# Weight fusion in f32, a root on ScalarE, two-row maxima, sums scaled on ScalarE and a new order of every queue in an attention-plus-experts block

### What is the reference?

```python
xn = layernorm(x)
# attention; in x @ w_qkv the first and last 32 rows of the contraction are rounded to f16
q, k, v = split(mixed_matmul(xn, w_qkv), 3)
y = softmax((q / sqrt(128)) @ k.T) @ v
att = y @ out_w.T + out_b
# experts: top 2 of 8 by xn @ router_w.T + router_b, gates by softmax of the two
for e in range(8):
    a, b = xin @ W[e], xin @ V[e]          # xin: rows of xn routed to e, W and V 128x256
    ffn[tok] += (a * silu(b)) @ W_out[e] * gate
out = x + att + ffn
```

### Which lines change?

The query/key and value/output weights are turned and multiplied in f32 (the f16-rounded bands are written back into the f32 weights first), in place of f16 high and low halves made partly on GpSimd. For the first 1024 tokens the root of the variance is taken on ScalarE (with its reciprocal on VectorE), and VectorE and ScalarE normalise two tiles each of every 512; GpSimd keeps the power and the other tokens. The negated maxima go through two-column matmuls into two rows, which are copied over a masked copy of the query that ScalarE makes itself; the 512-column masked product on TensorE is gone. The sums of all rounds but the last are scaled on ScalarE; VectorE only takes the reciprocal. GpSimd takes two more low halves in round 2 and one more in round 3. The order of every engine's queue is new.

```diff
+POOL_KB = ((0, 3, 6), (0, 3, 6), (0, 2, 3, 5, 6), (0, 2, 4, 6), (0, 3, 6), (0, 3, 6), (0, 3, 6), (0, 3, 6))
+
+DVE_NORM = ((0, 0), (1, 0))
+ACT_NORM = ((0, 1), (1, 1))
+POOL_NORM = tuple((g, h) for g in range(8) for h in range(2) if (g, h) not in DVE_NORM + ACT_NORM)
...
-            def masked_query(g):
-                act.wait_ge(qq_ps, g + 1)
-                act.activation(qq[:, g % 2, :], psX[:, 0, :], ACT.Copy).then_inc(qq_s, 1)
+            def query_band(g):
+                act.wait_ge(q_hi, g + 1)
+                if g >= 2:
+                    act.wait_ge(s_ps, (g - 1) * KB)
+                act.activation(qq[:, g % 2, :], qT[:, HI, cols(g)], ACT.Copy, scale=mid[:, 0:1]).then_inc(qq_mid, 1)
+
+            def max_rows(g):
+                act.wait_ge(rows_ps, g + 1)
+                act.wait_ge(qq_mid, g + 1)
+                act.activation(qq[0:2, g % 2, :], psX[0:2, 0, :], ACT.Copy).then_inc(qq_s, 1)
...
-            act.preload_act_table(ACT.Exp)
+            act.preload_act_table(ACT.Sqrt)
...
+            def root_of(u):
+                n = stat_tiles(u)
+                act.wait_ge(mv_s, u + 1)
+                act.wait_ge(zeroed, 1)
+                act.activation(std[:, n], mv[:, n, 1], ACT.Sqrt, bias=eps[:, 0:1]).then_inc(std_s, 1)
...
+            def scale_out(g, s):
+                t = g * G + s
+                act.wait_ge(inv_s, t + 1)
+                if s == 0:
+                    act.wait_ge(xg_out[g // 2], 16)
+                act.activation(attn[:, t, :], sum_bank(t)[:, 0:D], ACT.Copy, scale=inv_sum[:, t % 2:t % 2 + 1]
+                               ).then_inc(o_act, 1)
+
+            def weights_rounded():
                 act.wait_ge(qkv_s, 16)
-                act.activation(w_hl[:, HI, :], qkv_in, ACT.Copy, scale=W_SCALE).then_inc(small_hi, 1)
-
...
+            def band_rounded():
+                act.wait_ge(w_f16_s, 1)
+                act.activation(qkv_in[3 * LOW:P], w_f16[3 * LOW:P], ACT.Copy).then_inc(band_s, 1)
...
-                act.activation(wT, psS[:, 2, 0:3 * D].bitcast(F16).rearrange("p (s c) -> p s c", s=2), ACT.Copy
-                               ).then_inc(wT_s, 1)
-
-            def fused_high():
-                act.wait_ge(fused_ps, 1)
-                act.activation(fused[:, HI, :], psO[:, 0:2 * D], ACT.Copy, scale=1.0 / W_SCALE).then_inc(fused_s, 1)
-
-            weights_high(); out_weights_high(); router_weights_high(); turned_high(0); weights_turned()
-            turned_high(1); fused_high(); turned_high(2); query_high(0); turned_high(3); query_high(1)
...
+                act.activation(wT, psS[:, 2, 0:3 * D], ACT.Copy).then_inc(wT_s, 1)
+
+            def fused_high(c):
+                act.wait_ge(fused_ps[c], 1)
+                act.activation(fused[:, HI, c * D:(c + 1) * D], fused_bank(c)[:, 0:D], ACT.Copy, scale=W_SCALE
+                               ).then_inc(fused_hi[c], 1)
+
...
+            weights_rounded(); band_rounded(); router_weights_high(); root_of(0); weights_turned()
+            fused_high(0); fused_high(1); normalise(0, 1); root_of(1); exp_table(); turned_high(0)
+            normalise(1, 1); turned_high(1); query_high(0); query_band(0); query_high(1); query_band(1)
+            turned_high(2); turned_high(3); max_rows(0); exps(0, 0); exps(0, 1); exps(0, 2); exps(0, 3)
+            exps(0, 4); turned_high(4); query_high(2); exps(0, 5); exps(0, 6); turned_high(5); query_band(2)
...
+            def inverse_of(u):
+                n = stat_tiles(u)
+                dve.wait_ge(std_s, u + 1)
+                dve.reciprocal(rstd[:, n], std[:, n]).then_inc(rstd_dve, 1)
+                dve.wait_ge(rstd_dve, u + 1)
+                dve.scalar_tensor_tensor(out=shift[:, n], in0=mv[:, n, 0], scalar=-1.0, in1=rstd[:, n], op0=ALU.mult,
+                                         op1=ALU.mult).then_inc(shift_s, 1)
...
-            def scale_out(g, s):
+            def inverse_sum(g, s):
                 t = g * G + s
                 dve.wait_ge(pv_ps, t + 1)
-                sums = sum_bank(t)
-                dve.reciprocal(inv_sum[:, t % 2:t % 2 + 1], sums[:, D:D + 1]).then_inc(inv_s, 1)
+                dve.reciprocal(inv_sum[:, t % 2:t % 2 + 1], sum_bank(t)[:, D:D + 1]).then_inc(inv_s, 1)
+
+            def finish(g, s):
+                t = g * G + s
+                inverse_sum(g, s)
                 if s == 0:
                     dve.wait_ge(xg_out[g // 2], 16)
                 dve.wait_ge(inv_s, t + 1)
-                if g >= FUSED_G:
-                    dve.wait_ge(sum_in[g], 16)
-                    dve.scalar_tensor_tensor(out=attn[:, t, :], in0=sums[:, 0:D], scalar=inv_sum[:, t % 2:t % 2 + 1],
-                                             in1=x_sb[:, t, :], op0=ALU.mult, op1=ALU.add).then_inc(o_done, 1)
-                else:
-                    dve.tensor_scalar(attn[:, t, :], sums[:, 0:D], inv_sum[:, t % 2:t % 2 + 1], None,
-                                      ALU.mult).then_inc(o_done, 1)
+                dve.wait_ge(sum_in[g], 16)
+                dve.scalar_tensor_tensor(out=attn[:, t, :], in0=sum_bank(t)[:, 0:D], scalar=inv_sum[:, t % 2:t % 2 + 1],
+                                         in1=x_sb[:, t, :], op0=ALU.mult, op1=ALU.add).then_inc(o_dve, 1)
...
-            dve.tensor_scalar(ident_mid[:], ident16[:], mid[:, 0:1], None, ALU.mult).then_inc(consts, 1)
-            stats_of(0); stats_of(1); normalise(0); stats_of(2); turned_low(0); stats_of(3); fused_low()
-            stats_of(4); fused_band(); turned_low(1); fold_bias(); turned_low(2); turned_low(3); max_of(0, 0)
-            max_of(0, 1); turned_low(4); max_of(0, 2); turned_low(5); max_of(0, 3); turned_low(6)
-            max_columns(0); turned_low(7); router_scores(0); query_low(0); query_low(1); router_scores(1)
...
+            stats_of(0); moments_of(0); stats_of(1); stats_of(2); inverse_of(0); moments_of(1)
+            normalise(0, 0); fused_low(0); fused_band(0); router_weights_low(); stats_of(3); inverse_of(1)
+            fused_low(1); normalise(1, 0); turned_low(0); stats_of(4); moments_of(2); turned_low(1)
+            stats_of(5); router_scores(0); router_scores(1); max_of(0, 0); max_of(0, 1); max_of(0, 2)
+            max_of(0, 3); turned_low(2); max_columns(0); moments_of(3); router_scores(2); query_low(0)
+            query_low(1); stats_of(6); turned_low(3); max_of(1, 0); router_scores(3); stats_of(7)
...
-            def weights_up():
-                pool.wait_ge(qkv_s, 16)
-                pool.tensor_scalar(qkv_up, qkv_in, W_SCALE, 0.0, ALU.mult, ALU.add).then_inc(small_up, 1)
-
...
+            def band_rounded():
+                pool.wait_ge(w_f16_s, 1)
+                pool.tensor_copy(qkv_in[0:LOW], w_f16[0:LOW]).then_inc(band_s, 1)
...
+            def fuse_values(bank):
+                pe.wait_ge(wT_s, 1)
+                pe.wait_ge(small_in, 32)
+                mm(bank[:, 0:D], wT[:, 2 * D:3 * D], owT_in, True, True).then_inc(fused_ps[1], 1)
...
-            def masked_query(g):
+            def max_rows(g):
                 pe.wait_ge(max_lo, g + 1)
-                pe.wait_ge(consts, 2)
-                mm(psX[:, 0, :], ident_mid[:], qT[:, HI, cols(g)], True, False)
                 for t in range(G):
-                    ins = mm(psX[:, 0, t * P:(t + 1) * P], max_cols[:, t, :], ident16[:], False, t == G - 1)
-                ins.then_inc(qq_ps, 1)
+                    ins = mm(psX[0:2, 0, t * P:(t + 1) * P], max_cols[:, t, :], ident16[:], True, True)
+                ins.then_inc(rows_ps, 1)
             def scores(g, k):
                 n = g * KB + k
...
             def turn_weights():
                 pe.wait_ge(consts_i, 6)
-                pe.wait_ge(small_hi, 1)
-                pe.wait_ge(band_lo, 1)
-                bank = psS[:, 2, 0:3 * D].bitcast(F16)
-                for s in (HI, LO):
-                    for w in range(3):
-                        ins = pe.transpose(bank[:, (3 * s + w) * D:(3 * s + w + 1) * D], w_hl[:, s, w * D:(w + 1) * D],
-                                           ident16[:])
+                pe.wait_ge(band_s, 2)
+                for w in range(3):
+                    ins = pe.transpose(psS[:, 2, w * D:(w + 1) * D], qkv_in[:, w * D:(w + 1) * D], ident[:])
                 ins.then_inc(wT_ps, 1)
-            def fuse_weights():
+            def fuse_queries():
                 pe.wait_ge(wT_s, 1)
-                pe.wait_ge(small_lo, 2)
-                for c in range(2):
-                    o = psO[:, c * D:(c + 1) * D]
-                    (l_hi, r_hi), (l_lo, r_lo) = ((wT[:, s, 0:D], wT[:, s, D:2 * D]) if c == 0 else
-                                                  (wT[:, s, 2 * D:3 * D], owT[:, s, :]) for s in (HI, LO))
-                    mm(o, l_hi, r_hi, True, False)
-                    mm(o, l_hi, r_lo, False, False)
-                    ins = mm(o, l_lo, r_hi, False, True)
-                ins.then_inc(fused_ps, 1)
-
...
```

(144 more changed lines are left out.)

253 lines of the change are left out of this document (111 added, 142 removed), and 14 rows, old and new, of the table UNITS.

### What did one profiled run look like?

The page is one execution under the profiler, slowest core; times in us unless marked ns, Lnnn a source line. Parts: engine busy times, 40 slices in busy tenths (PEclk is TensorE's granted clock), DMA queues, the critical chain, the costliest instruction groups (busy, mean ns, idle before and its releaser), DMA issues.

```text
span 180.3 us, 3884 instructions
## 1 busy us (share of the span) xinstructions
PE 157.5 (87%) x1426; PEld 115.1 (64%) x1426; DVE 130.0 (72%) x341; ACT 95.1 (53%) x184; POOL 106.6 (59%) x156
## 2 busy tenths in 40 slices
PE   0064674999999999999999999999999998999984
PEld 0042323555467978767889877776787676767783
DVE  7995769659999578849586679956981878744532
ACT  2132322235855636493495482688825748768700
POOL 7899998221031036783546488789814567459930
PEclk9999999589999999999999999999999999999999
DMA  5999963970004000120301131113110231299641
GB/s 156 275 293 294 305 151 116 349 258 7 4 0 29 5 2 15 53 59 0 29 0 18 15 32 29 52 48 29 15 20 8 21 33 16 57 289 254 174 135 44
DMA packets 27234, 16.63 MB, mean 92 GB/s; under 512 B 5536, under 2 KB 26400, under 8 KB 27168
## 3 DMA queue, kind: packets, MB, share of 16 engines
q1 hardware_dynamic: 23680, 13.90, 27.2%
q0 software_dynamic: 2816, 2.16, 8.7%
q10 hardware_dynamic: 720, 0.34, 1.0%
HBM read 11.02 MB, written 7.60 MB: 103 GB/s over the span
## 4 chain that ended last, share of the span: by engine, by line
PE 81%; POOL 7%; DVE 6%; issue 4%; ACT 1%; ACTq 0%; POOLq 0%
PE psO L817 25%; PE psS L817 24%; PE psM L817 18%; PE psX L817 11%; PE psM L851 2%; DVE neg_max L492 2%; POOL rstd L717 2%; PE psM L919 1%; DVE max_cols L499 1%; DVE stats L431 1%; POOL xn L725 1%; POOL pp L677 0%; POOL own L709 0%; DVE xT L463 0%; DVE pp L507 0%
## 5 line engine op out<-in xcount | busy, mean ns | idle before, releaser
L492 DVE TENSOR_REDUCE neg_max<-psX 128x1 f32<-128x1024 f32 x30 | 36.5, 1217 | 5.9 <-PE psX L817 5.8
L331 ACT ACTIVATE pp<-psS 128x512 f16<-128x512 f32 x48 | 28.9, 601 | 19.5 <-PE psS L817 14.5
L817 PE MATMUL psS<-qT,xT 128*128 128x512 f16 x128 | 38.9, 387 | 0.0
L754 POOL TENSOR_TENSOR pp<-pf,pp 128x512 f16<-128x512 f32 x18 | 23.4, 1312 | 21.4 <-ACT pf L336 21.4
L788 POOL DMA_INDIRECT x_experts<-y_sb,to_row x16 | 25.1, 1566 | 17.4 <-ACT y_sb L375 9.6
L817 PE MATMUL psO<-vp,pp 128*128 128x129 f16 x528 | 33.7, 219 | 0.9 <-DVE xn L523 0.9
L817 PEld LDWEIGHTS psO<-vp,pp 128*128 128x128 f16 x528 | 31.6, 97 | 4.5 <-issue 1.1
L507 DVE TENSOR_TENSOR pp<-psS,pp 128x512 f16<-128x512 f32 x30 | 20.4, 686 | 9.4 <-ACT psS L338 9.3
L817 PE MATMUL psS<-qq,xT 128*128 128x512 f16 x64 | 24.7, 385 | 0.0
L851 PE MATMUL psM<-ident,xn 128*128 128x128 f32 x32 | 7.3, 373 | 14.6 <-DVE xn L441 9.2
L777 POOL DMA_INDIRECT xg<-xn_gates,from_row x16 | 16.7, 1043 | 5.4 <-issue 4.4
(11 more groups left out here) (160 smaller groups left out, 258.3 us busy)
## 6 DMA issues: line engine op xcount, KB each, us to landing
x_sb<-in_x SPq DMA_DIRECT2D x8, 256.0 KB, 7.1
xn_gates<-xn SPq DMA_DIRECT2D x4, 512.0 KB, 5.5
x_sb<-x_experts SPq DMA_DIRECT2D x8, 256.0 KB, 4.8
out<-xn SPq DMA_DIRECT2D x7, 256.0 KB, 2.3
wv<-in_w_in SPq DMA_DIRECT2D x1, 1024.0 KB, 6.9
wv<-in_v_in SPq DMA_DIRECT2D x1, 1024.0 KB, 10.5
xg<-xn_gates,from_row POOLq DMA_INDIRECT x16, 2.6
x_experts<-y_sb,to_row POOLq DMA_INDIRECT x16, 3.2
```

Of the source, the lines that this page charges most:

```text
L331: act.activation(pp[:, g % 2, HI, k, :], s, ACT.Exp, scale=1.0 / S_SCALE)
L492: dve.tensor_reduce(neg_max[:, g % 2, t:t + 1], max_banks(g, t).rearrange("p a c -> p (a c)"), AX, ALU.max, negate=True).then_inc(max_s, 1)
L754: pool.tensor_tensor(pp[:, g % 2, LO, k, :], pf[:, u % 3, :], pp[:, g % 2, HI, k, :], ALU.subtract).then_inc(low_pool, 1)
L817: return pe.matmul(o, a, b, start=first, stop=last)
```

### How fast was the old version?

| | before |
|---|---|
| median of 3 runs | 182.08 us |
| the profiled execution's own time | 182.03 us |
| its span in the profile | 180.3 us |
| TensorE busy | 157.5 us (87%) |
| VectorE busy | 130.0 us (72%) |
| GpSimd busy | 106.6 us (59%) |
| ScalarE busy | 95.1 us (53%) |
| TensorE's mean granted clock | 0.981 of full speed |

### What did the forecast say?

It took TensorE to bound the kernel: first how soon it gets dense work, then its own queue. 182.08 - 5.5 - 1.7 + 0.6 + 0.3 = 175.8, less 1 us of clock: 174.8 us, range 170.0 to 180.0.

### What happened to the run time?

Run time went down by 4.5%.

The changed kernel takes 174.29 us (median of 10 runs, 173.06 to 176.25) against 182.19 us for the kernel before beside it. The ratio is 0.9549, with a 95% interval of 0.9507 to 0.9590; the medians differ by 7.9 us. The ratios go by the runs of each kernel that lie within 1.5% of its fastest, while the medians keep every run (176.25 us is the one left out here).

The account below looks back on a forecast made before the run.

Parts of the forecast that it names:

- The start: Before 38 us: earlier weights and later statistics bring the first maxima to about 16.5 us, a gain counted as 5.5 us.
- The middle: Eight rounds: taking the 512-column masked product off TensorE saves some 0.21 us of its queue each, 1.7 us in all.
- The end: Last rounds: 28 scalings on ScalarE, 0.364 us each, make it slower than TensorE and cost about 0.6 us.
- The clock: Early stretch: of the 3.4 us that the lower clock costs over 14.8 us, 1 us returns.
- The sum: Whole kernel: all terms added to 182.08 us give 175.8 us, and 174.8 us with 1 us of clock returned.
- the reordering: Before 154 us: the new order may fill the gap or open others, put at plus 0.3 us.
- The slower side: TensorE waits about 0.3 us at each of 28 scalings, VectorE's maxima starve: 184 us; chance of slower 0.06.

### Why the prediction had the right time, with two of its terms wrong

**The main cause.** The gain is the new order of the queues at the start, on TensorE and VectorE alike. VectorE finishes the masked weights ahead of most of the later tokens' statistics and takes the four maxima in one go, and the first round's scores, which need 1024 tokens, run while half of the tokens are still to be turned. TensorE then stands and slows down less. With every part of the change kept but the later tokens turned ahead of the first scores again, the kernel took 186.16 us, 2.6% above the kernel before. With the root, the two-row maxima and the ScalarE scaling all undone and the order kept, it took 172.86 us. Scores of the first round begin at 25.53 us instead of 35.04 us. TensorE's idle time before 38 us fell by 5.6 us and the loss to the lower clock by 1.6 us; together 7.2 us, against 6.7 us in span.

**The start, "about 16.5 us for the first maxima, 5.5 us of it counted": the sizes were right, and a condition was missing.** The first maxima's matmul starts at 16.45 us and the idle time fell by 5.6 us. Part of this closeness is chance, as the kernels that kept this order with one or more other parts undone had the first maxima at 14.31 to 15.98 us. The prediction laid the gain to weights that are ready early and to statistics put later. That is indeed where most of the advance of the scores lies: 6.8 of 9.5 us come ahead of the first maxima. But it did not name the turning of the later tokens, and as long as it stands ahead of the scores, the early maxima are worth nothing. In the 186.16 us kernel the first maxima started at 16.14 us and the scores still at 37.00 us. The f32 weights alone, in the old order, gave 181.23 us, ratio 0.9980 with an interval across 1: the first maxima came 2.9 us earlier and TensorE then waited 3.08 us for GpSimd's tokens. The other half was not run by itself. In the kernel before the maxima were ready at 31.43 us and TensorE came to them 0.7 us later; with the first maxima left at 23.24 us and the changed kernel's 9.1 us from there to the scores, the scores would begin at about 32.3 us (an estimate), 2.7 us earlier. Whether the new order needs the f32 weights was not tried.

**The middle, "1.7 us for the masked product off TensorE": wrong.** With the product put back the kernel took 174.06 us, against 174.29 us. The prediction took the product's 0.21 us out of each of eight rounds and left the rest of the step as it was. But that rest changed too: four matmuls with two-column weights take 0.32 us where four with full weights take 0.22 us, and 0.10 us goes ahead of them. The step fell by about 0.02 us a round, some 0.2 us in all.

**The end, "ScalarE's 28 scalings cost 0.6 us": no such cost in the traces.** Each takes 0.37 us, as foretold, but TensorE keeps its pace in the last rounds. The prediction charged every exponential with its 0.60 us; the timeline of the changed kernel shows them start every 0.5 us:

```profile
155.39 0.37 ACT L433 ACTIVATE xn<-psO,inv_sum 128x128 f32<-128x128 f32 x1 [0.16 <-DVE inv_sum L600]
155.83 0.60 ACT L364 ACTIVATE pp<-psS 128x512 f16<-128x512 f32 x1
156.33 0.59 ACT L371 ACTIVATE psS<-psS 128x512 f32<-128x512 f32 x1
156.84 0.59 ACT L364 ACTIVATE pp<-psS 128x512 f16<-128x512 f32 x1
157.32 0.59 ACT L369 ACTIVATE pf<-psS 128x512 f32<-128x512 f32 x1
158.06 0.37 ACT L433 ACTIVATE xn<-psO,inv_sum 128x128 f32<-128x128 f32 x1
```

Four exponentials and a scaling fit into TensorE's 2.67 us (155.39 to 158.06). The Trainium skill, page "ScalarE: Activation LUTs", section "What ACT_TABLE_LOAD costs", says that back-to-back ACTIVATEs overlap by about 93 ns; the trace agrees, with 0.60 us long and 0.50 us apart. With the scaling back on VectorE the kernel took 173.65 us, a difference of 0.6 us that lies within the spread of the runs, and the wait ahead of the last sums was 0.4 us longer.

**The clock, "1 us of the 3.4 us returns": 1.6 us in the profiled run.** This share is the least steady: the granted clock from 23.2 to 38 us was 0.88 in the changed kernel and 1.00 with only the sums moved back to VectorE. A mean between the two levels, 2.4 and 1.2 GHz, is time at the lower one. Once up, it falls after TensorE stood, as between the turnings in the kernel before (0.58 from 30 to 35 us, after gaps of 1.1 us). At the start the level is low as well, though the clock row says 1.00: before 24 us two matmuls of 512 columns took 1.06 us in the kernel before, and 0.59 us at 26.16 us. The Trainium skill, page "TensorE: Matmul & The Clock Gate", section "What's actually happening", says that the low level is the default and that work lifts it; the slow matmuls at the start and the fall of the clock after the idle time agree with this.

**The sum.** It lands within 0.5 us of the median (174.8 against 174.29 us), and that is luck, because errors cancel: 1.5 us too much for the product, against 0.6 us for a cost at the end that the traces do not show, 0.3 us for the reordering, which no run shows clearly (the span less the early idle time and clock loss is 158.3 us before and 158.9 us after), and 0.6 us of the clock. The slower side (TensorE waiting at each of ScalarE's 28 scalings, and VectorE's maxima starved, 184 us) did not come: the list of what TensorE waited for in the changed kernel has no wait for the scalings and 0.5 us for the maxima.

### What carries over to other kernels?

Look at what stands ahead of the first dense work in TensorE's own queue, and whether that work needs it. With the first maxima early and the transposes of later tokens left in front, the first scores' inputs lay ready for 10.8 us, and nothing was gained. Then ask what sets the moment at which those inputs are ready, on the other engines' queues too: in the kernel before it was VectorE, with statistics and low halves of later tokens in between. Here only the two together paid. Price a queue step by the distance between starts of neighbours in a timeline, not by the mean duration, and price what is put in the place of a removed instruction as well.

### What did the runs show of the hardware that was not expected?

Here matmuls whose weights have two columns were not cheaper than those with 128: four of them (128 columns moving) took 0.32 us against 0.22 us, and their weights were loaded only as each run began (load and matmul both at 150.62 us), while with the product back the loads began 0.05 us ahead of their matmuls or more (at 148.97 us for the product at 149.02 us, at 149.41 us for the sum at 149.46 us). The Trainium skill, page "TensorE: Matmul & The Clock Gate", section "Step-by-step: what each phase is for", says that TensorE pulls weight loads ahead of matmuls in flight when their row groups do not conflict or when the load goes to the background weight buffer; the trace shows no such pull at the change from full to two-column weights and back. Why it stops there was not tried.
